# Graph attention kernel: the masked attention of the second network split into halves in SBUF and turned by a transposing DMA

### Which function is being tuned?

```python
def layer(h, params):
    wl, b_l, ws, b_s, wr, b_r, g, beta = params
    u = jnp.einsum('bid,bjd->bij', h, h) / temper
    a = jax.nn.softmax(u, axis=-1)
    delta = a * adjacency_matrix
    attn = delta / (jnp.sum(delta, axis=-1, keepdims=True) + 1e-10)
    hl = h @ wl.T + b_l
    hs = h @ ws.T + b_s
    hr = h @ wr.T + b_r
    diag_a = jnp.diagonal(attn, axis1=1, axis2=2)
    ctx = jnp.einsum('bij,bjd->bid', attn * upper, hl) + diag_a[..., None] * hs \
        + jnp.einsum('bij,bjd->bid', attn * lower, hr)
    mean = ctx.mean(-1, keepdims=True)
    var = ctx.var(-1, keepdims=True)
    o = (ctx - mean) / jnp.sqrt(var + LN_EPS) * g + beta
    return (jax.nn.relu(o), None)
```

### What was edited?

`attn` becomes a float16 buffer that holds both halves. ScalarE's scaling writes the high half straight into it; VectorE makes the low half from `ea`, the reciprocal sum and the high half, one instruction for each tile. One transposing DMA for each turn, issued by SyncE behind the transposes of the probabilities, writes `aT`. The four TensorE transposes, ScalarE's copy out of PSUM and VectorE's subtraction out of PSUM are gone, and with them the PSUM fill "A" of bank 7. VectorE's low half stands ahead of the last `weigh_full` of stage F in place of behind the first of E's second tile.

```diff
         diag = sb("diag", [P, 2 * T])
 
 
-        attn = sb("attn", [P, 2 * T, 2, N])
-        aT = sb("aT", [P, 2, 2 * T, P], F16)
+
+        attn = sb("attn", [P, 2 * T, 2, 2, N], F16)
+        aT = sb("aT", [P, 2 * T, 2, P], F16)
         d_half = {s_: sb(f"d_half_{s_}", [P, T, G, 2, D], F16) for s_ in "EF"}
         d_full = sb("d_full", [P, 2, G, D])
         c_s = {s_: sb(f"c_{s_}", [P, T, D]) for s_ in "EF"}
...
                 earlier_fills += [(f, back) for f in reversed(fills_of(i - back))]
             for (pg, pk), back in earlier_fills:
                 u = i - back - LAG[pg]
-                if BANK_OF[pg, pk] == mine and (joint_live(u) if pg in "UA" else live(u)):
+                if BANK_OF[pg, pk] == mine and (joint_live(u) if pg == "U" else live(u)):
                     name, k_read = last_read(pg, pk)
                     pe.wait_ge(sem[name], due(name, u, k_read))
                     return
...
             return {
                 "QK": ("q_lo", 2 * k + 2), "V": ("v_lo", k + 1), "S": ("s_sum", k + 1),
                 "O": ("o_ready", k + 1), "TF": ("tF_hi", 2 + k),
-                "U": ("u_exp", 1), "A": ("a_lo", 1),
+                "U": ("u_exp", 1),
                 "D" + g[1:]: (("hs" + g[1:], k // 3 + 1) if k % 3 == 2
                               else ("d_full" + g[1:], 2 * (k // 3) + k % 3 + 1)),
                 "C" + g[1:]: ("c_ready" + g[1:], k + 1),
...
                 sp.dma_start_transpose(hT["E"][:, :, :, :].rearrange("p c x (t n) -> p (c x t) n", t=T),
                                        z_nat[:, :, :, :, :].rearrange("p c x t d -> p (c x t d)"))\
                   .then_inc(sem["hE_turned"], 16)
+
+            def turn_attention(v):
+                sp.wait_ge(sem["a_hi"], due("a_hi", v))
+                sp.wait_ge(sem["a_lo"], due("a_lo", v))
+                if live(v - 1):
+                    if live(v - 2):
+                        sp.wait_ge(filled["CF"], nth("CF", v - 2, 1))
+                    sp.wait_ge(filled["CE"], nth("CE", v - 1, 1))
+                sp.nop(nofuse=True)
+                span = joint_span(v)
+                sp.dma_start_transpose(aT[:, span, :, :].rearrange("p t x i -> p (t x) i"),
+                                       attn[:, span, :, :, :].rearrange("p t x s j -> p (t x s j)"))\
+                  .then_inc(sem["a_turned"], 16)
 
             def move_queries(i):
                 sp.wait_ge(sem["q_lo"], due("q_lo", i, 3))
...
                         sp.dma_start_transpose(pT[:, t, :, :, :].rearrange("p a g k -> p (a g) k"),
                                                p_nat[:, t, :, :, :].rearrange("p a x k -> p (a x k)"))\
                           .then_inc(sem["p_turned"], 16)
+                if joint_live(v):
+                    turn_attention(v)
                 if is_first(i):
                     for r in range(2):
                         for half, at in ((slice(0, N), 0), (slice(N, P), 2)):
...
                 wait_bank(pe, i, g, 3 * t + 2)
                 dense(ps(g, 3 * t + 2)[:, 0:D], wround(r, 1), hT[stage_], t).then_inc(filled[g], 1)
 
-            def flip_attention(i, v):
-                wait_bank(pe, i, "A", 0)
-                pe.wait_ge(sem["attn"], due("attn", v))
-                for tile in joint_tiles(v):
-                    last = nc.tensor.transpose(ps("A", 0)[:, tile * P:(tile + 1) * P],
-                                               attn[:, tile, :, :].rearrange("p x j -> p (x j)"), ident[:, :])
-                last.then_inc(filled["A"], 1)
-
             def context(i, g, stage_, u, v, slot):
-                pe.wait_ge(sem["a_lo"], due("a_lo", v))
+                pe.wait_ge(sem["a_turned"], due("a_turned", v))
                 for t in range(T):
                     wait_bank(pe, i, g, t)
 
...
                     for n, (ah, dh) in enumerate(((1, 0), (0, 1), (0, 0))):
                         for gr in range(G):
                             own = slice(gr * N, (gr + 1) * N)
-                            last = nc.tensor.matmul(ps(g, t)[own, 0:D], aT[:, ah, slot + t, own], d_half[stage_][:, t, gr, dh, :],
+                            last = nc.tensor.matmul(ps(g, t)[own, 0:D], aT[:, slot + t, ah, own], d_half[stage_][:, t, gr, dh, :],
                                                     start=(n == 0), stop=(n == 2))
                     last.then_inc(filled[g], 1)
 
...
                         weigh_self(i, "DF", "F", 1, t)
                 if live(uE):
                     weigh_sides(i, "DE", "E", 0, 1, (0,))
-                if joint_live(v):
-                    flip_attention(i, v)
                 if live(u0):
                     attend(i, u0)
                 if live(uE):
...
                 weigh_sides(i, "DE", "E", 0, 0, (1,))
                 weigh_self(i, "DE", "E", 0, 0)
                 weigh_sides(i, "DE", "E", 0, 1, range(G))
-                flip_attention(i, v)
                 weigh_self(i, "DE", "E", 0, 1)
                 context(i, "CE", "E", uE, v, T)
                 for t in range(T):
...
                                                 accum_out=esum[:, tile:tile + 1])
                 last.then_inc(sem["u_exp"], 1)
 
-            def attention_scale(v):
+            def attention_hi(v):
 
                 act.wait_ge(sem["ea"], due("ea", v))
                 act.wait_ge(sem["rden"], due("rden", v))
                 if joint_live(v - 1):
-                    act.wait_ge(filled["A"], nth("A", v - 1, 0))
+                    act.wait_ge(sem["a_turned"], due("a_turned", v - 1))
                 for tile in joint_tiles(v):
-                    last = nc.scalar.activation(attn[:, tile, :, :], ea[:, tile, 0:2, :], ACT.Identity,
+                    last = nc.scalar.activation(attn[:, tile, 0, :, :], ea[:, tile, 0:2, :], ACT.Identity,
                                                 scale=rden[:, tile:tile + 1])
-                last.then_inc(sem["attn"], 1)
-
-            def attention_hi(v):
-
-                act.wait_ge(filled["A"], nth("A", v, 0))
-                if live(v - 1):
-                    if live(v - 2):
-                        act.wait_ge(filled["CF"], nth("CF", v - 2, 1))
-                    act.wait_ge(filled["CE"], nth("CE", v - 1, 1))
-                span = joint_span(v)
-                nc.scalar.copy(aT[:, 0, span, :], ps("A", 0)[:, span.start * P:span.stop * P]
-                               .rearrange("p (t i) -> p t i", i=P)).then_inc(sem["a_hi"], 1)
+                last.then_inc(sem["a_hi"], 1)
 
             def exp_scores(u, t):
                 act.wait_ge(sem["s_sub"], due("s_sub", u, t + 1))
...
                 if live(uF):
                     weigh_hi("F", uF, 0)
                 if joint_live(v):
-                    attention_scale(v)
+                    attention_hi(v)
                 if is_last(uF):
                     clip(uO)
                 if live(uF):
                     weigh_hi("F", uF, 1)
-                if joint_live(v):
-                    attention_hi(v)
                 if live(uE):
                     weigh_hi("E", uE, 1, (0,))
                 if live(i + 2) and not is_first(i + 1):
...
                 weigh_hi("E", uE, 0)
                 similarity_exp(v)
                 weigh_hi("E", uE, 1, (0,))
-                attention_scale(v)
+                attention_hi(v)
                 weigh_hi("E", uE, 1, (1,))
-                attention_hi(v)
                 weigh_hi("F", uF, 0)
                 weigh_hi("F", uF, 1)
 
...
                 nc.gpsimd.tensor_tensor(m_s[:, span, :], adjs[:, span, :], u_s[:, span, :], ALU.mult).then_inc(sem["m"], 1)
                 pool.wait_ge(sem["m"], due("m", v))
                 if joint_live(v - 1):
-                    pool.wait_ge(sem["attn"], due("attn", v - 1))
+                    pool.wait_ge(sem["a_hi"], due("a_hi", v - 1))
+                    pool.wait_ge(sem["a_lo"], due("a_lo", v - 1))
                     pool.wait_ge(sem["diag_sum"], due("diag_sum", v - 1))
                 tiles = span.stop - span.start
                 nc.gpsimd.tensor_tensor(ea[:, span, :, :], m_s[:, span, :].unsqueeze(2).to_broadcast([P, tiles, 3, N]),
...
 
             def attention_lo(v):
                 dve.wait_ge(sem["a_hi"], due("a_hi", v))
-                span = joint_span(v)
-                nc.vector.tensor_tensor(aT[:, 1, span, :], ps("A", 0)[:, span.start * P:span.stop * P]
-                                        .rearrange("p (t i) -> p t i", i=P), aT[:, 0, span, :], ALU.subtract)\
-                    .then_inc(sem["a_lo"], 1)
+                for tile in joint_tiles(v):
+                    last = nc.vector.scalar_tensor_tensor(attn[:, tile, 1, :, :], ea[:, tile, 0:2, :], rden[:, tile:tile + 1],
+                                                          attn[:, tile, 0, :, :], ALU.mult, ALU.subtract)
+                last.then_inc(sem["a_lo"], 1)
 
             def weigh_full(g, stage_, r, u, t, parts):
 
...
                 if joint_live(v) and not is_last(uF):
```

(20 more changed lines are left out.)

### Where does the old version spend its time?

How to read it: one execution, slowest core, us unless ns; L and a number is a source line. 1 busy time by engine, 2 the same in 40 slices (tenths; PEclk the granted TensorE clock), 3 DMA queues, 4 the chain that set the end, 5 groups by cost and what they waited for, 6 DMA issues and landing times.

```text
span 1251.8 us, 45451 instructions
## 1 busy us (share of the span) xinstructions
PE 1164.8 (93%) x16832; PEld 817.1 (65%) x16832; DVE 922.9 (74%) x2052; ACT 732.6 (59%) x1662; POOL 1028.0 (82%) x1271
## 2 busy tenths in 40 slices
PE   3559999999999999999999999999999999999674
PEld 2447677676677776766777767667777676667442
DVE  4766788777777877777778777777787777767544
ACT  3546665656666666566666665666666656655431
POOL 3768888898988888989888889998888899887642
PEclk9779999999999999999999999999999999999796
DMA  7856756555666555556665555666665555664211
GB/s 203 194 117 122 141 132 129 107 127 122 138 140 144 125 123 115 122 124 135 143 143 127 121 110 126 126 135 143 141 129 119 110 128 127 135 133 95 56 16 26
DMA packets 385404, 154.93 MB, mean 124 GB/s; under 512 B 340304, under 2 KB 377040, under 8 KB 385360
## 3 DMA queue, kind: packets, MB, share of 16 engines
q1 hardware_dynamic: 376656, 141.74, 52.2%
q0 software_dynamic: 8704, 12.58, 6.0%
HBM read 40.25 MB, written 25.17 MB: 52 GB/s over the span
## 4 chain that ended last, share of the span: by engine, by line
PE 90%; DVE 2%; POOL 2%; DMA 2%; issue 1%; ACT 1%; SPq 1%; POOLq 0%; DVEq 0%; ACTq 0%
PE bank L482 31%; PE bank L454 23%; PE bank L444 15%; PE bank L535 5%; PE bank L516 5%; PE bank L557 4%; PE bank L469 3%; PE bank L436 2%; PE bank L501 2%; DVE w_lo L1069 1%; DMA qx_both<-q_both 1%; DMA hT_A<-h_nat 0%; SPq L351 0%; DMA pT<-p_nat 0%; POOL p_nat L982 0%
## 5 line engine op out<-in xcount | busy, mean ns | idle before, releaser
L1145 DVE TENSOR_TENSOR d_full<-bank,bias_rows 128x384 f32<-128x384 f32 x256 | 142.4, 556 | 131.2 <-PE bank L482 130.6
L482 PE MATMUL bank<-w_hi,hT_E 128*64 128x384 f16 x1536 | 208.6, 333 | 4.8 <-issue 3.3
L482 PE MATMUL bank<-w_hi,hT_F 128*64 128x384 f16 x1536 | 202.4, 332 | 0.0
L444 PE MATMUL bank<-hT_A,w_hi 128*128 128x256 f16 x1152 | 192.8, 275 | 0.0
L444 PE MATMUL bank<-hT_A,w_lo 128*128 128x256 f16 x576 | 158.7, 275 | 18.3 <-DMA hT_A<-h_nat 18.3
L929 POOL TENSOR_TENSOR d_half_E<-d_full,d_half_E 128x384 f16<-128x384 f32 x128 | 124.4, 1048 | 18.7 <-ACT d_half_E L700 15.5
L482 PE MATMUL bank<-w_lo,hT_F 128*64 128x384 f16 x768 | 128.8, 330 | 0.6 <-issue 0.6
L482 PE MATMUL bank<-w_lo,hT_E 128*64 128x384 f16 x768 | 129.2, 331 | 0.0
L482 PEld LDWEIGHTS bank<-w_hi,hT_F 128*64 128x64 f16 x1536 | 88.5, 111 | 55.0 <-issue 19.7
L482 PEld LDWEIGHTS bank<-w_hi,hT_E 128*64 128x64 f16 x1536 | 89.4, 111 | 53.4 <-issue 20.1
L444 PEld LDWEIGHTS bank<-hT_A,w_hi 128*128 128x128 f16 x1152 | 113.4, 98 | 13.9
(11 more groups left out here) (131 smaller groups left out, 3218.8 us busy)
## 6 DMA issues: line engine op xcount, KB each, us to landing
v_dup<-v_both SPq DMA_DIRECT2D x128, 198.0 KB, 5.7
x_ln<-x SPq DMA_DIRECT2D x32, 384.0 KB, 3.9
x_res<-x SPq DMA_DIRECT2D x32, 384.0 KB, 3.6
qx_both<-q_both SPq DMA_DIRECT2D x128, 96.0 KB, 2.3
out<-x_res SPq DMA_DIRECT2D x32, 384.0 KB, 2.5
out<-y POOLq DMA_DIRECT2D x32, 384.0 KB, 6.9
adj<-adj SPq DMA_DIRECT2D x64, 64.0 KB, 2.3
adjs<-adj SPq DMA_DIRECT2D x31, 128.0 KB, 4.2
```

The lines of the kernel that those rows point to most:

```text
L444: last = nc.tensor.matmul(out_ap, wh[:, w, c, m * P:(m + 1) * P], h_[:, c, hh, node0:node0 + nodes], start=(n == 0), stop=(n == 3 * C - 1))
L482: last = nc.tensor.matmul(out[side * N:(side + 1) * N, 0:D], h_[:, c, hh, at], wh[:, wround(r, which), c, :], start=(n == 0), stop=(n == 3 ...
L1145: nc.vector.tensor_tensor(dst, ps(g, 3 * t + which)[:, 0:D], bias_rows[:, r, which // 2, :], ALU.add)\
```

### What were the times without the change?

| what | before |
|---|---|
| time, median of 3 (lowest to highest) | 1250.06 us (1249.7 to 1250.41) |
| profiled execution: time, span | 1253.45 us, 1251.8 us |
| TensorE matmul busy | 1164.8 us (93%) |
| VectorE busy | 922.9 us (74%) |
| ScalarE busy | 732.6 us (59%) |
| GpSimd busy | 1028.0 us (82%) |
| mean granted clock of TensorE | 0.971 |
| DMA, bytes moved, mean rate | 154.93 MB, 124 GB/s |
| chain that ended last, share on TensorE | 90% |
| of it L482, L454, L444, L535, L516, L557, L501 | 31, 23, 15, 5, 5, 4, 2% |

### Did it help?

The kernel now needs 2.5% more time.

| what | before | after |
|---|---|---|
| time, median of 4 (lowest to highest) | 1249.88 us (1248.79 to 1250.41) | 1279.24 us (1278.22 to 1285.45) |
| ratio of the mean times, 95% interval | | 1.0246 (1.0213 to 1.0280) |
| span of the profiled execution | 1251.8 us | 1277.7 us |
| mean granted clock of TensorE | 0.971 | 0.972 |

What follows compares the result with a forecast made beforehand. TensorE was taken to bound the kernel where the change acts: 1250.1 us less 17.5 for the flips plus 2 is 1234.6, given as 1235.5 for waits of VectorE and GpSimd, range 1230 to 1247 us.

Steps and rivals of the forecast that it cites:

- four flips less are worth 0.57 us of it: TensorE, steady turn: of the four flips' 0.59 us about 0.57 is saved, as a seam between two kinds of matmul remains.
- 17.5 less 2: Whole kernel: 31 turns of about 0.57 us save 17.5 us, and the last but one turn costs 2 us.
- The low half takes 0.9 us on VectorE and stands in an idle gap of 0.91 us: VectorE, steady turn: four smaller subtractions, 0.9 us by estimate, stand where it idled 0.91 us; later work slips by little.
- the slack of the turned attention: Steady turn: the DMA lands at about 627.9 us, TensorE asks at 629.2, so 1.3 us of slack are left.
- The DMA is hidden in steady turns: Steady turns: the transposing DMA lands 3.9 us after its issue, before TensorE asks for the turned attention.
- The strongest way to a slower kernel: DMA lands 2.5 us later, TensorE waits 1.2 us every turn against 0.57 saved: 1270 us; slower by over 0.2% overall: 0.12.
- 2 us at the seam turn: Last but one turn: the DMA ends 1 us later and TensorE's clock may fall in the longer gap; 2 us taken.
- The last turn stays even: Last turn: it waits for other halves too and stays about even.

### Why was the prediction wrong?

**TensorE bounds the steady turn, and four flips less are worth 0.57 us of it: right as to TensorE's own work.** With the change made but for the computation of the low half, a steady turn was 0.54 us shorter in the mean. The shortest turns gained 0.71 us, more than the flips' 0.59, so nothing was lost at the join of two kinds of matmul. The kernel took 1232.80 us against 1249.83, 17.0 us less where the sum had 17.5 less 2; of the 20.5 us by which the two profiled spans differ, 15.0 are in the 28 steady turns, so the closeness of the totals is in part luck.

**The low half takes 0.9 us on VectorE and stands in an idle gap of 0.91 us, so later work slips by little: this is the step that failed.** The gap was VectorE's wait for TensorE's fill and ended at 623.01 us, while ScalarE's scaling, without which the low half cannot start, ended at 622.90: by the prediction's own rows only 0.11 us of the 0.91 was left. After the change VectorE first idled 0.75 us for ScalarE, then spent 1.14 us on the low half, and the next bias add began 1.1 us late. Pushed back so, two small instructions ran beside a pair of GpSimd's and took 0.66 and 1.02 us in place of 0.16 and 0.48. The bias add of stage E's second tile was 2.1 us late. The main cause of the slower time is this low half on VectorE: with its four instructions alone added to the kernel before, with no DMA and the flips kept, the kernel took 1278.23 us, the changed kernel 1279.24; with them alone left out of the changed kernel it took 1232.80. How much of it is the low half's own 1.14 us and how much the hold-ups behind it is read from the timelines and was not tried by itself.

**What hangs on the bias add was not followed.** The prediction checked the slack of the turned attention alone. Bias add, ScalarE's high half, three pieces of GpSimd's work in its order (a low half, the residual addition of 1.96 us, the last low half) and TensorE's last products form a second chain. It had about 0.8 us of slack: counted from the transposes of `c_E`, GpSimd's part ended 25.63 us into the turn, and TensorE came to it at about 26.4. It now ends at 26.87, and TensorE, 0.5 us earlier without the flips, waits 0.96 us. The flips' gain is lost inside that wait, and the turn goes from 35.8 to 36.45 us, in ten of 28 turns to 37 or a little more.

**Why some turns take 37 us.** In them one tiny instruction ahead of the scaling, the denominator of 128x4, takes 0.68 to 0.93 us, where it takes 0.16 to 0.27 in the other 18, and everything that hangs on it starts later. It runs beside GpSimd's pair of low halves of stage F.

**The DMA is hidden in steady turns: right.** The median landing was 3.1 us after the issue where 3.9 was taken, and TensorE's first products with the attention started without a wait. The same DMA added alone to the kernel before left it at 1250.42 us against 1249.83. The strongest way to a slower kernel that the prediction named, a late landing, was thus not the one that happened, though its price of 1270 us came within 10 us of the time by another road, which is luck. It becomes real when the low half is put later: with it behind the first bias add of stage E's second tile TensorE waited 2.46 us for the DMA in the turn read, and the kernel took 1313.23 us.

**2 us at the seam turn, of a later start and a fallen clock: right, 2.2 us were measured.** TensorE waited 5.22 us there for the DMA and began the products 0.85 us later in the turn than before, where 1 us was forecast. Over these products its granted clock was 0.50, the lower level of 1.2 GHz, where it had been 1.00 before, and the twelve of them took 2.13 us in place of 1.17.

**The last turn stays even: wrong, it lost 3.3 us.** This is a second, smaller miss. The low half of two tiles took 4.94 us, as four GpSimd instructions of 3.95 us together ran beside it, and the DMA started behind it:

```profile
1253.96 4.94 DVE L1110 SCALAR_TENSOR_TENSOR attn<-ea,rden,attn 128x128 f16<-128x128 f32 x2
```

```profile
1254.53 3.95 POOL L921 TENSOR_TENSOR d_half_F<-d_full,d_half_F 128x384 f16<-128x384 f32 x4
```

The first row is of VectorE's timeline of the changed kernel, the second of GpSimd's. TensorE then waited 6.51 us for the turned attention, where it had waited 3.75 us before.

**Sum.** Forecast: -17.5 in the turns, +2 at the seam. Measured in the two traces: +22.65 us over 28 steady turns, -1.83 and +0.15 in the two behind them, +2.23 at the seam, +3.3 in the last, and -0.60 at the start, together +25.9 us of span.

### What carries over to other kernels?

Work moved to an engine that is "only" 74% busy has to be followed to everything behind it in that engine's order, and each of those results to the next engine that waits for it; the slack to compare with is that of the tightest of these chains, here 0.8 us, and not that of the data that was moved. A gap that ends with another engine's result is no room for an instruction that becomes ready only at its end. And where VectorE and GpSimd are both busy, a gap on VectorE is room for an instruction with two inputs in SBUF only as far as no such GpSimd instruction runs in it: putting the two mask instructions into a gap of 1.13 us made the changed kernel another 38 us slower (1317.14 us), as its first delay pushed the low half into the next pair and the DMA behind its need.

### What did the runs show of the hardware?

VectorE instructions with two inputs in SBUF were held up by GpSimd instructions running beside them. The 128x4 product of the diagonal took 0.16 us where nothing held it and 0.66 or 0.84 beside GpSimd's subtractions; the 128x256 mask 0.48 us, and 1.02, 1.23 or 1.99; the low half of four tiles 1.14 us, and 2.02 or 2.46. The held ones ended at or a little behind the end of a GpSimd instruction. The reductions over 128x256, with one input, took 0.41 us in the mean of each of these kernels, also where one ran inside a GpSimd instruction:

```profile
631.23 1.81 POOL L912 TENSOR_TENSOR ea<-m_s,sides 128x768 f32<-128x768 f32 x1
```

```profile
632.42 0.41 DVE L1090 TENSOR_REDUCE easum<-m_s 128x4 f32<-128x256 f32 x1
632.93 0.16 DVE L1093 SCALAR_TENSOR_TENSOR den<-esum,easum 128x4 f32<-128x4 f32 x1
```

These rows are of the changed kernel. The `den` row has two SBUF inputs and starts 0.11 us ahead of the end of `ea` at 633.04: there was little left to be held up for.

The Trainium skill, page "SBUF — State Buffer", section "Who interferes with whom", states that a VectorE instruction with two SBUF inputs contends with a GpSimd instruction that reads SBUF, that `tensor_reduce` never does on trn2, and that the shared ports are an exclusive lock, where the order of issue decides who waits. By that rule, the steady turns agree: the diagonal's 0.16 became 0.66 us behind a GpSimd instruction that had begun 0.27 us earlier, the reductions stayed at 0.41. The last turn does not show the order plainly: VectorE's low half of 4.94 us began at 1253.96 us, 0.57 us ahead of the first of GpSimd's four subtractions, and ended last; GpSimd was then at the issue of a DMA (1253.66 us, 1.29 us long). What held it there stays open.

The mask's first instruction has one SBUF input and still took 1.08 us in place of 0.28 when it stood beside a GpSimd low half of stage E (715.89 us, 0.93 us long, against 715.88 to 716.96 us; the changed kernel with diagonal and mask moved behind the bias adds). The same page and section lists `tensor_scalar` among those that can take both port pairs; that row agrees with it.

A transposing DMA of 128 rows by 1024 float16 elements from SBUF to SBUF landed 3.1 us after its issue (median in the changed kernel). In the kernel before, 31 of that size and two of half the size, 8.4 MB, added to a queue whose transfers already took 52% of the DMA engines' time, changed the kernel's time by nothing that can be measured (ratio 1.000, 0.9985 to 1.0016).
